# A Mamba-style mixer with its four chunks taken stage by stage, and its output products moved into its own block

**Profile.** One profiled execution on the slowest core, in us unless ns is written; L12 is line 12 of the kernel. 1 busy time (PEld: TensorE's weight loads), 2 busy tenths in 40 slices (PEclk: granted clock), 3 DMA queues, 4 the chain that ended last, 5 costly groups with the idle time before them and its releaser, 6 DMA issues. The chain is left out here.

```text
span 1497.6 us, 26304 instructions
## 1 busy us (share of the span) xinstructions
PE 1242.7 (83%) x7619; PEld 968.8 (65%) x7620; DVE 1043.4 (70%) x1648; ACT 525.9 (35%) x1200; POOL 383.3 (26%) x443
## 2 busy tenths in 40 slices
PE   6668990686789999989899999999999986769990
PEld 6546880565567767767677677677677655748870
DVE  6643336988478878879788688788788775344435
ACT  2411110367345444434444344444444330201110
POOL 1044650610112112121122212122121213036640
PEclk9999995798899999999999999999999995569995
DMA  9479446135723233323323232232333203944449
GB/s 362 155 313 359 162 140 238 37 113 169 207 81 107 77 95 92 82 79 97 91 72 109 73 88 92 73 101 80 93 94 88 66 8 129 411 155 163 161 139 343
DMA packets 111969, 209.42 MB, mean 140 GB/s; under 512 B 13711, under 2 KB 40955, under 8 KB 107543
## 3 DMA queue, kind: packets, MB, share of 16 engines
q1 hardware_dynamic: 96832, 150.86, 31.6%
q0 software_dynamic: 14784, 57.68, 10.9%
q10 hardware_dynamic: 278, 0.10, 0.0%
HBM read 145.67 MB, written 62.91 MB: 139 GB/s over the span
## 5 line engine op out<-in xcount | busy, mean ns | idle before, releaser
L1217 ACT ACTIVATE x_tok<-bank,dt_tok 128x64 f32<-128x64 f32 x512 | 119.1, 315 | 466.9 <-PE bank L1043 466.9
L1032 PE MATMUL bank<-xn_hi,w_hi 128*128 128x512 f32 x512 | 216.1, 422 | 12.8 <-DVE w_lo L1261 12.8
L1094 PE MATMUL bank<-wo_hi,y_both 128*128 128x512 f32 x512 | 203.9, 440 | 2.5 <-DVE xres L1338 2.5
L1032 PE MATMUL bank<-xn_hi,w_lo 128*128 128x512 f32 x512 | 202.5, 396 | 0.0
L1032 PE MATMUL bank<-xn_lo,w_hi 128*128 128x512 f32 x512 | 202.3, 395 | 0.0
L1387 POOL TENSOR_TENSOR b_dec<-b_tok,wts 128x128 f32<-128x128 f32 x128 | 57.0, 445 | 487.6 <-DVE wts L1301 487.6
L695 DVE TENSOR_TENSOR mix_y_sb<-bank,mix_eb 128x512 f32<-128x512 f32 x78 | 54.0, 692 | 167.6 <-issue 89.6
L1301 DVE TENSOR_TENSOR_SCAN wts<-a_flat,ident 128x512 f32<-128x512 f32 x128 | 155.6, 1216 | 10.8 <-issue 10.8
L1338 DVE SCALAR_TENSOR_TENSOR xres<-bank,rs_grp,xres 128x512 f32<-128x512 f32 x128 | 95.8, 748 | 82.6 <-PE bank L1094 72.7
L1279 DVE SCALAR_TENSOR_TENSOR x_c<-x_raw,par,x_c 128x512 f32<-128x512 f32 x192 | 145.6, 759 | 11.0 <-DVE x_c L1279 4.3
L483 PE MATMUL bank<-mix_w_hi,mix_xg_T_hi 128*128 x312 | 130.9, 419 | 10.9 <-issue 10.9
(11 more groups left out here) (239 smaller groups left out, 2281.5 us busy)
## 6 DMA issues: line engine op xcount, KB each, us to landing
a_flat<-a_rows SPq DMA_DIRECT2D x128, 256.0 KB, 3.4
mix_w_raw<-pair_rows SPq DMA_DIRECT2D x16, 1024.0 KB, 12.8
w_raw<-in_L_attn_W_in_dram SPq DMA_DIRECT2D x36, 256.0 KB, 3.0
mix_w_raw<-in_L_ffn_expert_w_dram SPq DMA_DIRECT2D x8, 1024.0 KB, 11.6
xn_rows<-mix_xn SPq DMA_DIRECT2D x8, 1024.0 KB, 13.9
w_parts_hi<-mix_w_hi SPq DMA_DIRECT2D x8, 1024.0 KB, 19.6
w_parts_lo<-mix_w_lo SPq DMA_DIRECT2D x8, 1024.0 KB, 22.0
g_rows<-g_stage SPq DMA_DIRECT2D x16, 512.0 KB, 2.8
```

Source lines behind the costliest of these rows:

```text
L1032: last = nc.tensor.matmul(banks[i % 2][:], w_grp[pw][:, i, k, :], xn[px][:, k, b.tb * BLK:(b.tb + 1) * BLK], start=(k == 0 and n == 0), st ...
L1094: last = nc.tensor.matmul(banks[7][:], y_part[py][:, j, i * P:(i + 1) * P], wo[pw][:, j, :], start=(j == 0 and n == 0), stop=(j == CT - 1 ...
L1217: last = nc.scalar.activation(x_tok[:, c % 2, h * HD:(h + 1) * HD], banks[2 + c % 2][:, h * HD:(h + 1) * HD], ACT.Copy, scale=dt_tok[:, ds ...
```

**Starting point.**

- median of 3 runs: 1502.71 us (1501.9 to 1503.38)
- the profiled execution: 1499.3 us, span 1497.6 us
- mean granted clock of TensorE: 0.912
- busy over the span: PE, DVE, ACT, POOL: 83%, 70%, 35%, 26%

**Computes.**

```python
x = x + 0.5 * ffn(layernorm(x))      # 8 experts, the 2 best of each token
x = x + mixer(layernorm(x))
x = x + 0.5 * ffn(layernorm(x))
```

```python
a  = exp(softplus(dt + dt_bias) * -exp(A_log))
s  = a[t] * s + dt[t] * x[t] (outer) B[t]          # over the 1024 tokens of a sequence
y  = s @ C[t] + D * x[t]
y  = rmsnorm_per_group(y * silu(z)) * norm_w @ W_out + b_out
```

**Patch.** PE now takes a block in stages: the products inside all four chunks, the four state products into four parts of bank 4, input tile XA of the next block, the products across the chunks (now added to what the inside ones left in banks 5 and 6), the input tiles XB, ZA, ZB, the sums of squares of this same block, all eight transposes of the next block's x, and this block's four output tiles, which use banks 7, 0, 1, 7. `chunk_products` is split into three functions, and `b_dec`, `x_tok` and `state` hold four chunks. The decays of B move from POOL (four instructions a block) to DVE (two, a half block each), `weigh` becomes two instructions for half a block each. The waits follow: for instance `out_tile` 3 waits for the addition of tile 0, `in_tile` XA and XB for additions of the block before, and `load_block` for `u_ready` of the block before. `take_y`, `split_y_lo`, `add_squares`, `root` and `mean_square` now work on the block itself, not on the one before. Four small tensors move to the first block's memory. Some first and last steps outside the loop follow the same order. Of the functions that were printed above only the new lines are shown here:

```diff
+        half_banks, out_banks_of = (banks[2], banks[3]), (banks[7], banks[0], banks[1], banks[7])
...
-            if b.first and i < 2:
+            if i in (ZA, ZB) or b.n == 1:
+                pe.wait_ge(in_taken, b.count(IN_TILES, i - 1))
+            elif b.first:
                 pe.wait_ge(bc_taken, NQ * BC_TILES - 1 + i)
             else:
-                pe.wait_ge(in_taken, b.count(IN_TILES, i - 1))
+                pe.wait_ge(out_added, b.plus(-2).count(QT, i + 2))
...
+        def turn_x(pe, b):
+            pe.wait_ge(silu_done, b.count(2, 2))
+            if not b.first:
+                pe.wait_ge(tok_ready, b.count(QT))
+            for c in range(QT):
+                for j in range(CT):
+                    first = c % 2 * GC + j * P
+                    last = nc.tensor.transpose(half_banks[c // 2][:, first:first + P], x_c[:, b.par, j, c * P:(c + 1) * P], ident[:])
+                if c % 2:
+                    last.then_inc(turn_done, 1)
+        def inside_chunks(pe, b):
+            if not b.first:
                 pe.wait_ge(v_ready, b.count(1))
+            for c in range(QT):
+                t = slice(c * P, (c + 1) * P)
+                pe.wait_ge(wts_ready, b.count(2, c // 2 + 1))
+                pe.wait_ge(tok_ready, b.count(QT, c + 1))
+                for hh in range(GH):
+                    j, h = hh // 2, hh % 2
+                    last = nc.tensor.matmul(banks[5 + j][h * HD:(h + 1) * HD, t], x_tok[:, c, hh * HD:(hh + 1) * HD],
+                                            wts[:, c, hh * P:(hh + 1) * P], start=(c == 0), stop=True, skip_group_check=True)
+                last.then_inc(intra_done, 1)
+        def state_products(pe, b):
+            if not b.first:
+                pe.wait_ge(state_ready, b.count(QT - 1))
+                if b.half:
+                    pe.wait_ge(carried, b.in_parity(1))
+            for c in range(QT):
+                for h in range(GH):
+                    first = c * P + h % 2 * HD
+                    last = nc.tensor.matmul(banks[4][h * NS:(h + 1) * NS, first:first + HD], b_dec[:, c, h * NS:(h + 1) * NS],
+                                            x_tok[:, c, h * HD:(h + 1) * HD], start=True, stop=True, skip_group_check=True)
+            last.then_inc(p_done, 1)
+        def across_chunks(pe, b):
+            pe.wait_ge(cdec_made, b.count(1, 1))
+            for c in range(QT):
+                t = slice(c * P, (c + 1) * P)
+                if c:
+                    pe.wait_ge(state_ready, b.count(QT - 1, c))
+                elif b.half:
+                    pe.wait_ge(carried, b.in_parity(1))
+                else:
+                    continue
                 for j in range(CT):
                     rows = slice(j * 2 * NS, (j + 1) * 2 * NS)
+                    last = nc.tensor.matmul(banks[5 + j][:, t], state[rows, c, :], c_ring[rows, b.par, t], start=False, stop=True,
+                                            skip_group_check=True)
+            last.then_inc(y_done, 1)
...
+                if not b.first:
+                    pe.wait_ge(out_added, b.count(QT))
+            elif i == QT - 1:
+                pe.wait_ge(out_added, b.count(QT, 1))
+            elif not b.last:
+                pe.wait_ge(in_taken, b.plus(1).count(IN_TILES, ZA + i))
             for j in range(CT):
...
         def tensor_block(pe, b):
+            nx = b.plus(1)
+            inside_chunks(pe, b)
+            state_products(pe, b)
+            if not b.last:
+                in_tile(pe, nx, XA)
+            across_chunks(pe, b)
+            if not b.last:
+                in_tile(pe, nx, XB)
+                in_tile(pe, nx, ZA)
+                in_tile(pe, nx, ZB)
+            sum_squares(pe, b)
+            if not b.last:
+                turn_x(pe, nx)
+            for i in range(QT):
+                out_tile(pe, b, i)
...
         def scalar_block(act, b):
             nx = b.plus(1)
             if b.tb == 0:
                 split_wo_hi(act, b)
+            if not b.last:
+                take_in(act, nx, XA)
+            if weights_change(b, NQ - 2):
+                split_w_hi(act, next_weights(b), XA)
+            if not b.last:
+                take_in(act, nx, XB)
+            take_y(act, b)
+            if not b.last:
+                silu_x(act, nx, 0)
+                take_in(act, nx, ZA)
+                silu_x(act, nx, 1)
+                take_in(act, nx, ZB)
+            if weights_change(b, NQ - 2):
+                split_w_hi(act, next_weights(b), XB)
+            if not b.last:
+                for c in range(QT):
+                    tokens_x(act, nx, c)
+            if weights_change(b, NQ - 2):
+                split_w_hi(act, next_weights(b), ZA)
+                split_w_hi(act, next_weights(b), ZB)
...
+        def decay_b(dve, b, half):
+            if half == 0:
                 dve.wait_ge(blk_in[b.par], b.in_parity(BLK_LOADS * 16))
+                if not b.first:
+                    dve.wait_ge(p_done, b.count(1))
+            dve.wait_ge(scan_done, b.count(QT, 2 * half + 2))
             dve.sem_inc(waited, 1)
+            both = slice(2 * half, 2 * half + 2)
+            last = wts[:, both, :].rearrange("p c (h t) -> p c h t", h=GH)[:, :, :, P - 1:P]
+            nc.vector.tensor_tensor(b_dec[:, both, :].rearrange("p c (h n) -> p c h n", h=GH),
+                                    b_tok[:, b.par, :].rearrange("p (c n) -> p c n", c=QT)[:, both, None, :].to_broadcast([P, 2, GH, NS]),
+                                    last.to_broadcast([P, 2, GH, NS]), ALU.mult).then_inc(dec_ready, 1)
+        def weigh(dve, b, half):
+            dve.wait_ge(dec_ready, b.count(2, half + 1))
+            dve.sem_inc(waited, 1)
+            both = slice(2 * half, 2 * half + 2)
+            w = wts[:, both, :].rearrange("p c (h t) -> p c h t", h=GH)
+            g = g_in[:, b.par, :].rearrange("p (c t) -> p c t", c=QT)[:, both, None, :].to_broadcast([P, 2, GH, P])
+            nc.vector.tensor_tensor(w, w, g, ALU.mult).then_inc(wts_ready, 1)
...
+                dve.wait_ge(p_done, b.count(1, 1))
+            else:
+                dve.wait_ge(state_ready, b.count(QT - 1, c))
             dve.sem_inc(waited, 1)
+            made = banks[4][:, c * P:c * P + 2 * HD]
+            if b.half == 0 and c == 0:
+                ins = nc.vector.tensor_copy(state[:, 1, :], made)
             else:
+                ins = nc.vector.scalar_tensor_tensor(state[:, (c + 1) % QT, :], state[:, c, :], e_ring[:, b.par, c * P + P - 1:c * P + P], made,
                                                      ALU.mult, ALU.add)
+            ins.then_inc(state_ready if c < QT - 1 else carried, 1)
...
         def vector_block(dve, st, b):
             nx = b.plus(1)
+            if not b.first:
+                add_out(dve, b.plus(-1), QT - 1)
+            if not b.last:
+                scan_decay(dve, nx, 0)
+            for c in range(QT - 1):
                 chunk_state(dve, b, c)
             if b.tb == 0:
                 split_wo_lo(dve, b)
+            if weights_change(b, NQ - 1):
+                split_w_lo(dve, next_weights(b), ZA)
+                split_w_lo(dve, next_weights(b), ZB)
+            if not b.last:
+                scan_decay(dve, nx, 1)
+                scan_decay(dve, nx, 2)
+                decay_b(dve, nx, 0)
+            finish_y(dve, b)
+            if weights_change(b, NQ - 2):
+                split_w_lo(dve, next_weights(b), XA)
+            if not b.last:
+                convolve(dve, st, nx, 0)
+                convolve(dve, st, nx, 1)
+            split_y_lo(dve, b)
+            if not b.last:
+                scan_decay(dve, nx, 3)
+                weigh(dve, nx, 0)
+            mean_square(dve, b)
+            if weights_change(b, NQ - 2):
+                split_w_lo(dve, next_weights(b), XB)
+            add_out(dve, b, 0)
+            if not b.last:
+                decay_b(dve, nx, 1)
+                weigh(dve, nx, 1)
+            add_out(dve, b, 1)
+            add_out(dve, b, 2)
...
         def pool_block(pool, b):
+            if not b.last:
+                decay_c(pool, b.plus(1))
+            add_squares(pool, b)
+            root(pool, b)
...
-                sp.wait_ge(state_ready, b.plus(-1).count(QT))
+                sp.wait_ge(u_ready, b.plus(-1).count(1))
...
         def sync_block(sp, b):
+            if b.last:
+                return
             nx = b.plus(1)
             nxt = b.g + b.k // NQ + 1
+            for c in range(QT - 1):
+                load_a(sp, nx, c)
+            if weights_change(b, NQ - 1):
+                load_w(sp, nxt, ZB)
+            load_block(sp, nx)
+            load_a(sp, nx, QT - 1)
+            if weights_change(b, 1):
+                load_w(sp, nxt, XA)
+                load_w(sp, nxt, XB)
+            if weights_change(b, NQ - 2):
+                load_w(sp, nxt, ZA)
+            if weights_change(b, NQ - 1):
+                load_wo(sp, nxt)
...
```

(24 more changed lines are left out.)

203 lines of the change are left out of this document (40 added, 163 removed).

**Outcome.** Faster: a run takes 5.4% less time than it did.

Four runs of the changed kernel gave a median of 1421.61 us (1416.2 to 1424.42), four of the kernel before 1502.31. The ratio is 0.9461, its 95% interval 0.9443 to 0.948: 81 us, or 5.4%, faster. The forecast was 1424. The profiled execution took 1423.64 us.

A forecast was written before the change was run, and what follows sets the result against it. PE, 95% busy, was taken to bound the loop. 400.05 + 2.5 + 31 x 24.2 + 23.2 = 1176.0 saves 78 us on 1499.3, giving 1421, and 1424 with the runs' median distance; range 1398 to 1456.

The forecast's parts named there:

- PE's own work: PE's products, transposes and output tiles in one block of the loop: 23.5 us if PE never waits.
- The loss to waits: PE's waits per block: 0.2 us in a plain block, and 0.5 more on average, giving 24.2 us a block.
- DVE's chain past the convolutions to the first output addition: DVE's work from `finish_y` on: ready at 22.0 us in the block, just when output tile 3 would start.
- the second rival: DVE's chain from `finish_y` to output tile 3 decides every block: up to 25.3 us a block, 1425 to 1459, chance 0.24.
- The collision: POOL's addition of the squares falls on DVE's second convolution and `split_y_lo`: 1.1 us added to DVE's chain.
- DVE's stop at the end of the loop: DVE's 2.00 us stop comes again between two output additions, with room there; its move is the largest single gain.
- The clock: PE's clock in the loop: stays at 2.4 GHz because no PE wait reaches 1 us.
- the rival's 5 us a block: Clock rival: late squares idle PE and halve its clock, 2 + 3 us a block, 1579 us in all, chance 0.05.
- Decays on VectorE: Two `decay_b` a block on DVE, 0.45 us each, bounds 0.35 and 0.68, neither on PE's path.
- The start: First inside product, at 400.05 before: 1.5 us later for added DVE work, plus 1 us for a cold first block.
- The end: The last block, without input tiles to hide its chain: 23.2 us with latencies, output tiles in three banks.

The follow-up runs named there:

- the second kernel: The changed kernel with the two decays of B per block made by POOL instead of DVE: 1413.05 us.
- fifth: The changed kernel with the second half's decay of B on DVE ahead of the first output addition instead of behind it: 1417.13 us.
- sixth kernel: The second kernel with the second `weigh` moved ahead of the first output addition: 1425.3 us.
- the third: The changed kernel with two transposes directly ahead of each output tile instead of all eight in one run: 1430.51 us.
- the tenth: The changed kernel with POOL's addition of the squares removed and both halves summed by PE: 1391.87 us.
- twelfth kernel: The tenth kernel with the second decay of B on DVE ahead of the first output addition: 1389.05 us, ratio 0.9248 to the kernel before.

**Why the prediction came out near, and where its steps failed.**

The total was right, 1421.6 for 1424. From the first inside product to the end of the last addition the prediction has 1176.0 - 402.55 = 773.5 us; the trace has 774.5 (404.25 to 1178.7), of which the last block, from 1156.43, takes 22.3 and the 31 blocks ahead of it 24.26 each. Two terms of a block were mis-sized, and they cancel, so that the total came this near is in part luck.

- **PE's own work** was put at 23.5 us and is 22.6. Inside and state products were kept at 0.83 us a chunk from the earlier trace rows, where each kind came in runs of eight. In long runs four chunks cost 2.48 instead of 3.3, and the products across 1.09 instead of 1.7. The alternating kernel shows the 0.8 us at their place. Transposes went the other way, 0.85 for 0.5.
- **The loss to waits** was put at 0.2 us in a plain block and 0.7 on average, and is 24.13 - 22.63 = 1.5. The listed waits (23.7 + 4.2 us in 600) are 1.1 of it; the rest, with the low clock in it, was not taken apart. Its place was named wrong too. The prediction followed DVE's chain past the convolutions to the first output addition and output tile 3, where the loop has next to no wait. The same chain feeds the second SiLU, and the transposes stand ahead of the output tiles. By the prediction's own layout the six taps with the collision end at 8.1 + 2.6 + 4.6 + 1.1 = 16.4, and with 0.65 of SiLU x is ready at 17.1, ahead of 17.3: with its too long PE path the wait was hidden in the sum. In the plain block of the trace PE's path is shorter: the squares end at 642.34 - 626.23 = 16.1, and the transposes start at 16.35. DVE's has lost room too: two scans and a `decay_b` hold `finish_y` until 633.33, although the products across end at 632.82. Where the weights change, a split of 1.28 us comes on top (677.96 above), and the wait is over 1 us. So the second rival, DVE's chain in every block, had its half of the truth: in three of four blocks PE waits 1 to 2 us for that chain.
- **The collision** of POOL's addition with DVE's taps was forecast at 1.1 us; it is 0.85 us of DVE's time, and the runs without the addition and with it on PE show that it and POOL's step ahead of the squares are worth 30 to 32 us of 1422. The Trainium skill, "SBUF — State Buffer", section "Who interferes with whom", states an exclusive lock on the shared ports. The trace agrees: the tap issued beside the addition takes 1.55 us at 687.65 and ends 0.55 us after POOL does, while the taps without POOL take 0.75. POOL's side, for which the prediction had no row, shows too: its addition takes 1.36 us in the last block, where there are no taps, and 1.71 at 615.89, where it starts 0.57 us ahead of the end of a running tap. That is 0.35 us, less than the 0.7 that the prediction allowed for.
- **DVE's stop at the end of the loop** was called the largest single gain and said to come again. Neither held. It is worth some 7.5 us (the written-out loop), and after the change the output additions run on without it, with 21 instruction packets in place of 53. The larger part hangs on the order: with the transposes behind the output tiles 73 of the 81 us are gone.
- **The clock** was to stay at 2.4 GHz. Its mean is 0.97, no better than the 0.97 of the earlier trace rows, because waits of 1.03 and 2.04 us behind the eight short products of the squares are followed by the 1.2 GHz level in 11 blocks of 29. The forecast that no wait reaches 1 us failed. The price is small next to the rival's 5 us a block: 1.1 us for a step of 23.97 instead of 22.85, 2.1 for 26.06 instead of 24.01, and nothing in the steps of 25 us (25.03 with it, after the transposes of 570.69, and 25.17 without, after 762.12).
- **Decays on VectorE**, "neither on PE's path", cost 8.5 us, by the second kernel. By what path is open: PE's wait at L1047 did not shrink there. The first takes 0.40 us and stands in DVE's full stretch ahead of `finish_y`, not in free time; the second takes 0.76, above its upper bound of 0.68, because it runs beside POOL's `decay_c`. `weigh` at 1.2 us was right.
- **The start** came 1.7 us later than forecast. A run of transposes ahead of the mixer's loop that the diff doesn't touch starts at 278.48 before and at 281.16 after, and in the twelve other kernels between 278.55 and 281.20. So 2.7 us of the later start lie within the spread of the executions, and the change itself cost 1.5 us there and not 2.5.
- **The end** was right to 0.9 us: the last block took 22.3 for 23.2. Its last rows, with DVE's waits for the output tiles, which come from three banks:

```profile
1172.68 0.75 DVE L1386 SCALAR_TENSOR_TENSOR xres<-bank,rs_grp,xres 128x512 f32<-128x512 f32 x1 [2.49 <-PE bank L1116]
1175.23 0.75 DVE L1386 SCALAR_TENSOR_TENSOR xres<-bank,rs_grp,xres 128x512 f32<-128x512 f32 x1 [1.80 <-PE bank L1116]
1176.61 0.75 DVE L1386 SCALAR_TENSOR_TENSOR xres<-bank,rs_grp,xres 128x512 f32<-128x512 f32 x1 [0.63 <-PE bank L1116]
1177.96 0.75 DVE L1386 SCALAR_TENSOR_TENSOR xres<-bank,rs_grp,xres 128x512 f32<-128x512 f32 x1 [0.61 <-PE bank L1116]
```

The 3.02 us of the earlier trace rows ahead of the last addition are 0.61.

Still open: why equal waits of 1.03 us are sometimes followed by a low clock and sometimes not; why the groups of the second kernel stay in step; and how the 30 to 32 us divide between the held-up tap and the earlier squares.

**What to carry to other kernels.**

A chain that feeds several consumers must be laid out against the first of them in the engine's order, not against the one that waited before. Price short matmuls by the length of the run they will stand in. Look at whom a small sum on another engine holds up: here PE hardly waited for the sum (4.2 us in 600), but for the SiLU behind the tap that the sum delayed, and PE made the sum itself for less than that wait.

**What the hardware did that was not expected.**

- 32 + 32 short matmuls in two long runs take 2.48 us, in alternating runs of eight 0.84 us a chunk, 3.3 in all.
- A wait of PE of 1.03 us was followed by the 1.2 GHz level in some blocks (813.36) and not in others (762.12). Waits of 0.96 to 0.99 us never were in the second, fifth and sixth kernel, but in the third three were (474.29, 570.04, 665.76); and in the tenth the level fell once behind a wait of 0.29 (774.05; granted clock 0.83 from 770 to 780). The Trainium skill, "TensorE: Matmul & The Clock Gate", section "Part 1: The HAM clock gate", says that the throttled clock is the default and activity releases it. The trace agrees as far as that the level falls behind waits, and in the tenth and twelfth kernel, with 1.6 and 0.2 us of such waits in 600, it fell once and never.
- A tap of DVE issued while POOL added the squares took 1.55 to 1.79 us, once a block, all others 0.75.
- POOL took 1.36 to 1.43 us for the 128x256 product of `decay_b`, DVE 0.40.
- Writing out DVE's loop took the instruction packets from 53 to 31 and the stops of 2.0 us away. That the packets were DVE's is likely, not shown.
